# Gated expert block: the loads of experts two to four moved ahead of the first activation transposes, with the work on them re-ordered

### Which function is being tuned?

```python
def _L0_xattn_ref(hidden_states, token_ids, Wg, Wu, Wd):       # S = 4 experts, all three weights are ctx_2048
    expert_ids = jnp.minimum(tid // tokens_per_expert, E - 1)
    for e in range(E):
        g = jax.nn.silu(jnp.einsum('bsd,fd->bsf', hidden_states, Wg[e]))
        u = jnp.einsum('bsd,fd->bsf', hidden_states, Wu[e])
        y = jnp.einsum('bsf,df->bsd', g * u, Wd[e])
        out = jnp.where((expert_ids == e)[..., None], y, out)
...
def _L0_ffn_ref(x, W_base, b_base, A_s, B_s, A_r, B_r, W_router, b_router):
    base_out = jax.lax.stop_gradient(jnp.einsum('bsd,df->bsf', x, W_base) + b_base)
    shared_out = jnp.einsum('bsr,rf->bsf', jnp.einsum('bsd,dr->bsr', x, A_s), B_s)
    gates = jax.nn.softmax(jnp.einsum('bsd,de->bse', x, W_router) + b_router, axis=-1)
    topk_w, topk_i = jax.lax.top_k(gates, TOP_K)
...
x = x + jnp.tanh(g_xattn[0]) * _L0_xattn_ref(_layernorm(x, axis=-1), itok_BxS_13_99985, ctx_2048, ctx_2048, ctx_2048)
x = x + jnp.tanh(g_ffn[0]) * _L0_ffn_ref(_layernorm(x, axis=-1), L0_ffn_W_base, ...)
```

### What was edited?

SyncE's list has all loads of experts two to four ahead of `transpose_act(0)`: expert two behind the first three gathers, three and four behind the fourth (a second mark by GpSimd). On GpSimd each gather goes ahead of the root beside it, `y_scales(0)`, `(1)` and `(2)` come one item later, and the first four stores of `x2` may go from item 11 instead of 13. On ACT and DVE the squares and halves of experts two to four come behind the activations and norms of the items beside them, one half an item on DVE for experts three and four. On PE `ct_total(1)` stands behind the first `product_y` and `ct_total(3)` one item later. The exponents of the FFN weights move from iterations 8 and 9 to 10.

```diff
--- before.py
+++ after.py
@@ -339,9 +339,10 @@
             load_ct(0, 1)
             expert_of_rank += [order_of(s) for s in range(1, S)]
             sp.dma_start(br[:], b_router.partition_broadcast(P)).then_inc(br_loaded, 16)
-            sp.wait_ge(first_gathered, 1)
-            load_ct(1, 0)
-            load_ct(1, 1)
+            for s in range(1, S):
+                sp.wait_ge(first_gathered, min(s, 2))
+                load_ct(s, 0)
+                load_ct(s, 1)
 
             def transpose_h(q):
                 sp.wait_ge(h_lo_ready, q - DMA_FROM + 1)
@@ -359,16 +360,12 @@
                 sp.dma_start_transpose(h2T[l % 3][:], h2_split[l % 3][:]).then_inc(h2T_landed[l % 3], 16)
 
             transpose_act(0)
-            load_ct(2, 0)
             transpose_act(1)
-            load_ct(2, 1)
             transpose_act(2)
-            load_ct(3, 0)
+            transpose_h(5)
             transpose_act(3)
-            transpose_h(5)
-            load_ct(3, 1)
+            transpose_h(6)
             transpose_act(4)
-            transpose_h(6)
             transpose_h(7)
             for q in range(FIRST_STEADY, ITEMS):
                 transpose_act(q - 1)
@@ -491,34 +488,36 @@
             nc.gpsimd.memset(gathered_mark[:], 0.0).then_inc(first_gathered, 1)
             item_root(0)
             gather(3)
+            pool.wait_ge(first_gathered, 1)
+            nc.gpsimd.memset(gathered_mark[:], 0.0).then_inc(first_gathered, 1)
             item_root(1)
+            gather(4)
             item_root(2)
-            gather(4)
+            gather(5)
             item_root(3)
-            gather(5)
+            gather(6)
+            item_root(4)
             y_scales(0)
-            item_root(4)
-            gather(6)
+            gather(7)
             item_root(5)
-            gather(7)
+            pool.wait_ge(extra_rows_ready, 1)
+            gather(8)
             item_root(6)
             y_scales(1)
-            pool.wait_ge(extra_rows_ready, 1)
-            gather(8)
+            gather(9)
             item_root(7)
-            gather(9)
             item_root(8)
             gather(10)
             next_gather, next_store = 11, 0
             for n in range(9, ITEMS):
                 item_root(n)
-                if n == 11:
+                if n == 12:
                     y_scales(2)
                 for q in range(next_gather, min(ITEMS, next_gather + 2)):
                     gather(q)
                     next_gather = q + 1
                 for t in range(next_store, min(SUMMED, next_store + 2)):
-                    if t < 4 and n >= 13 or n >= EXTRA_AT + EXTRAS + 6 and tile_position(t) + 1 <= n - 4:
+                    if t < 4 and n >= 11 or n >= EXTRA_AT + EXTRAS + 6 and tile_position(t) + 1 <= n - 4:
                         store_x2(t)
                         next_store = t + 1
 
@@ -687,22 +686,22 @@
             silu_of(1)
             hT_hi(3)
             act_hi(1)
+            norm(4)
+            silu_of(2)
+            hT_hi(4)
+            act_hi(2)
             ct_square(1, 1)
-            silu_of(2)
-            norm(4)
-            act_hi(2)
-            hT_hi(4)
             silu_of(3)
+            norm(5)
+            act_hi(3)
+            h_hi(5)
             ct_hi(1, 0)
-            act_hi(3)
             ct_hi(1, 1)
-            norm(5)
-            h_hi(5)
             norm(6)
             h_hi(6)
-            ct_square(2, 0)
             silu_of(4)
             act_hi(4)
+            ct_square(2, 0)
             norm(7)
             h_hi(7)
             ct_square(2, 1)
@@ -718,11 +717,11 @@
                     h2_norm(q + 2 - ITEMS)
                     h2_hi(q + 2 - ITEMS)
                 if q == 6:
+                    ct_hi(2, 0)
+                if q == 7:
                     ct_square(3, 1)
-                if q == 7:
-                    ct_hi(2, 1)
                 if q == 8:
-                    ct_hi(3, 1)
+                    ct_hi(3, 0)
                 if W_SPLIT_AT <= q < W_SPLIT_AT + KC:
                     if q == W_SPLIT_AT:
                         act_e.wait_ge(w_scale_ready, 1)
@@ -733,9 +732,9 @@
                 silu_of(q)
                 act_hi(q)
                 if q == 6:
-                    ct_hi(2, 0)
-                if q == 7:
-                    ct_hi(3, 0)
+                    ct_hi(2, 1)
+                if q == 8:
+                    ct_hi(3, 1)
             nc.scalar.preload_act_table(ACT.Exp)
             h2_norm(2)
             h2_hi(2)
@@ -967,8 +966,8 @@
             transpose_h(4)
             z_lo_by_hi(3, 0)
             z_hi_by_lo(3, 0)
+            product_y(0, 0)
             ct_total(1)
-            product_y(0, 0)
             product_y(1, 0)
             pe.wait_ge(tables_ready, 1)
             keys = {q: key_of(q) for q in (4, 5)}
@@ -982,7 +981,7 @@
             for q in range(FIRST_STEADY, ITEMS):
                 key, y_key = key_of(q), key_of(q - LAG)
                 product_z(q, key)
-                if q == 6:
+                if q == 7:
                     ct_total(3)
                 product_y(q - LAG, y_key)
             next_key, last_key = key_of(ITEMS - 2), key_of(ITEMS - 1)
@@ -1298,43 +1297,42 @@
             ct_scales(0)
             first_rows(1)
             first_norm()
+            ct_lo(0, 0)
             first_rows(2)
-            ct_lo(0, 0)
             hT_lo(0)
             ct_lo(0, 1)
             hT_lo(1)
             first_rows(3)
             activate(0)
             hT_lo(2)
-            extra_rows()
+            first_rows(4)
             act_lo(0)
-            scale_tables(0)
             activate(1)
-            first_rows(4)
             hT_lo(3)
             act_lo(1)
+            scale_tables(0)
+            extra_rows()
+            first_rows(5)
             activate(2)
-            first_rows(5)
+            hT_lo(4)
             act_lo(2)
-            hT_lo(4)
+            first_rows(6)
             activate(3)
             ct_scales(1)
             scale_tables(1)
+            h_lo(5)
+            act_lo(3)
             ct_lo(1, 0)
-            act_lo(3)
             ct_lo(1, 1)
             add_product(0)
-            first_rows(6)
-            h_lo(5)
-            add_product(1)
             h_lo(6)
             activate(4)
+            add_product(1)
             first_rows(7)
             act_lo(4)
-            add_product(2)
             h_lo(7)
             first_rows(8)
-            target_tables()
+            add_product(2)
             activate(5)
 
             def tile_stats(l):
@@ -1395,12 +1393,14 @@
             for q in range(FIRST_STEADY, ITEMS):
                 if q == 6:
                     ct_scales(2)
-                if q == 7:
+                if q == 8:
                     ct_scales(3)
                 adds_extra = EXTRA_AT <= q - LAG - 1 < EXTRA_AT + EXTRAS
                 if not adds_extra:
                     add_product(q - LAG - 1)
                 act_lo(q - 1)
+                if q == 9:
+                    scale_tables(2)
                 if adds_extra:
                     h_lo(q + 2)
                     if q - LAG - 1 == EXTRA_AT:
@@ -1419,24 +1419,24 @@
                     item_aggregate(q + 3)
                 else:
                     tile_aggregate(q + 3 - ITEMS)
+                if q == 10:
+                    w_exponent()
+                activate(q)
+                if q == 6:
+                    target_tables()
+                    ct_lo(2, 0)
                 if q == 7:
-                    ct_lo(2, 0)
-                if q == 8:
                     ct_lo(2, 1)
-                    ct_lo(3, 0)
-                    w_exponent()
-                if q == 9:
-                    ct_lo(3, 1)
+                if q in (8, 9):
+                    ct_lo(3, q - 8)
+                if q == 10:
                     w_scales()
-                if q == 9:
-                    scale_tables(2)
                 if W_SPLIT_AT <= q < W_SPLIT_AT + KC:
                     w_lo(q - W_SPLIT_AT)
                 if q == W_SPLIT_AT + KC:
                     dve.wait_ge(w_hi_ready, KC + 1)
                     nc.vector.scalar_tensor_tensor(up_split[:, 1], up_stage[:], scale_of(S_UP)[0:LORA + 1], up_split[:, 0],
                                                    ALU.mult, ALU.subtract).then_inc(w_lo_ready, 1)
-                activate(q)
             add_product(ITEMS - 3)
             act_lo(ITEMS - 1)
             tile_stats(3)
```

### Where does the old version spend its time?

How to read it: one execution, slowest core, us unless ns; L and a number is a source line. 1 busy time by engine, 2 the same in 40 slices (tenths; PEclk the granted TensorE clock), 3 DMA queues, 4 the chain that set the end, 5 groups by cost and what they waited for, 6 DMA issues and landing times.

```text
span 210.7 us, 3783 instructions
## 1 busy us (share of the span) xinstructions
PE 186.1 (88%) x1061; PEld 103.3 (49%) x1061; DVE 146.6 (70%) x431; ACT 120.4 (57%) x222; POOL 115.7 (55%) x194
## 2 busy tenths in 40 slices
PE   7587979794799998959999989999999999999970
PEld 2353535331344443423444434556777777777740
DVE  4987777755557799355699776766677877876570
ACT  4757585644748732374557656725576775775420
POOL 5577655064315651885417776611577777876341
PEclk9958999999599999996999999999999999999998
DMA  4867259985837795579956999763479999998942
GB/s 99 318 196 277 54 135 147 257 200 157 163 84 174 150 136 101 138 184 176 202 100 154 198 215 223 163 133 68 60 108 137 147 110 140 139 122 133 146 68 89
DMA packets 59891, 31.62 MB, mean 150 GB/s; under 512 B 53170, under 2 KB 53170, under 8 KB 59875
## 3 DMA queue, kind: packets, MB, share of 16 engines
q1 hardware_dynamic: 55058, 18.58, 46.4%
q0 software_dynamic: 4816, 12.85, 29.6%
HBM read 10.71 MB, written 7.86 MB: 88 GB/s over the span
## 4 chain that ended last, share of the span: by engine, by line
PE 57%; DVE 14%; DMA 8%; issue 7%; ACT 6%; POOL 5%; POOLq 1%; ACTq 0%; DVEq 0%
PE ffn_b L824 6%; PE ffn_a L824 5%; PE actT_ps L842 5%; PE z_ps L842 5%; PE y_ps L842 4%; DMA actT<-act_split 4%; PE ffn_b L828 3%; DVE ct_split L1060 3%; PE z_ps L824 3%; PE ffn_a L828 3%; PE ffn_b L842 3%; PE y_ps L824 3%; PE z_ps L847 2%; DMA xg<-x_rows,row_index 2%; PE actT_ps L847 2%
## 5 line engine op out<-in xcount | busy, mean ns | idle before, releaser
L622 ACT ACTIVATE act_split<-act 128x512 f16<-128x512 f32 x19 | 11.9, 629 | 27.6 <-DVE act L1233 26.1
L545 POOL DMA_INDIRECT out<-scaled,row_index x14 | 22.4, 1601 | 9.2 <-ACT scaled L668 4.6
L440 POOL TENSOR_SCALAR var_eps<-item_stats_t 128x1 f32<-128x1 f32 x19 | 8.5, 449 | 34.0 <-DVE item_stats_t L1202 33.7
L471 POOL DMA_INDIRECT xg<-x_rows,row_index x19 | 19.5, 1029 | 5.0 <-issue 3.6
L842 PE MATMUL actT_ps<-ct_split,actT 128*128 (+1 forms) x72 | 18.7, 407 | 2.0 <-DMA actT<-act_split 1.7
L630 ACT ACTIVATE h<-xg,item_centre,item_rstd 128x512 f32<-128x512 f32 x18 | 14.5, 807 | 9.4 <-POOL item_centre L450 9.4
L824 PE MATMUL ffn_a<-w_split,hT 128*128 128x316 f16 x88 | 18.7, 296 | 0.0
L483 POOL DMA_INDIRECT out<-xg,row_index x14 | 16.1, 1153 | 4.2 <-issue 1.9
L824 PE MATMUL ffn_b<-w_split,hT 128*128 128x314 f16 x88 | 18.4, 296 | 0.0
L842 PE MATMUL y_ps<-ct_split,actT 128*128 (+1 forms) x72 | 17.3, 383 | 0.0
L527 POOL TENSOR_SCALAR var_eps<-stats 128x1 f32<-128x1 f32 x16 | 8.2, 512 | 16.5 <-DVE stats L1205 16.5
(11 more groups left out here) (241 smaller groups left out, 475.4 us busy)
## 6 DMA issues: line engine op xcount, KB each, us to landing
ct_stage<-ct SPq DMA_DIRECT2D x8, 512.0 KB, 4.7
w_stage<-w_ffn SPq DMA_DIRECT2D x4, 315.0 KB, 4.3
hT<-h_split SPq DMA_TRANSPOSE x30, 3.9
xg<-x_rows,row_index POOLq DMA_INDIRECT x19, 4.0
actT<-act_split SPq DMA_TRANSPOSE x19, 4.5
out<-xg,row_index POOLq DMA_INDIRECT x16, 2.7
up_stage<-w_up SPq DMA_DIRECT2D x1, 224.0 KB
out<-scaled,row_index POOLq DMA_INDIRECT x14
```

The source lines that it names most:

```text
L471: nc.gpsimd.indirect_dma_start(cols(xg, q), None, x, bass.IndirectOffsetOnAxis(row_index[:, q:q + 1], 0)).then_inc(x_landed[q], 16)
L545: nc.gpsimd.indirect_dma_start(out, bass.IndirectOffsetOnAxis(row_index[:, q:q + 1], 0), scaled[t % 3][:], None, compute_op=ALU.add).then_ ...
L622: nc.scalar.activation(act_split[q % 2][:, 0:D], act[:], ACT.Copy).then_inc(act_hi_ready, 1)
```

### How fast was the old version?

| what | before |
|---|---|
| median time (range of 3) | 212.91 us (211.37 to 212.97) |
| the profiled execution: own time, span in the profile | 212.56 us, 210.7 us |
| busy PE, DVE, ACT, POOL | 88%, 70%, 57%, 55% of the span |
| mean granted clock of PE, share of full speed | 0.955 |
| busiest of 40 slices of the span, data moved by DMA | 318 GB/s |

### What was expected?

PE was taken to set the pace from 20 to 135 us, its waits adding to the end. Gains of 5.9, 3.3 and smaller ones, together up to 11 us, less 5.5 put back, left 5.9: 207.0 us, range 203.0 to 212.0.

### Did it help?

The edit saved 3.7% of the run time.

| | before | after |
|---|---|---|
| median time | 212.94 us | 204.55 us (204.12 to 205.25, 4 runs) |
| ratio, 95% interval | | 0.963 (0.957 to 0.969) |
| profiled execution: span | 210.7 us | 203.4 us |
| busy PE, DVE, ACT, POOL | 88%, 70%, 57%, 55% | 91%, 72%, 59%, 57% |
| mean granted clock of PE | 0.955 | 0.966 |

The account below looks back on a forecast made before the run.

Parts of the forecast that it names:

- first reason: PE's 3.9 us wait at ct_total(2), 50 us: expert three's load is issued late; loading earlier frees about 5.9 us.
- The second reason: PE's 2.44 us wait at 95 us, from GpSimd standing at y_scales(2) for DVE's tables; moving these frees 3.3 us.
- What was to come back: 5.5 us put back for crowded DVE from 70 to 80 us and early loads beside gathers, ahead of first actT.
- a wait of 1.4 us at `product_y(1)`: PE's 1.4 us wait for actT(1) may shrink, as no load then runs beside it.

### Why was the prediction right in the time and wrong in its first reason?

**The main cause.** The kernel went from 212.9 to 204.6 us (ratio 0.963, 0.957 to 0.969) because the fixed lists of ACT, DVE, SyncE and GpSimd were put in another order, not because the experts were loaded sooner. With the loads of experts two to four moved forward alone the kernel took 0.9986 (0.9933 to 1.0038) of its time; with the whole change but the loads in their old places it took 0.9624 (0.9525 to 0.9724). The late part of the change, which is the later y_scales(2) with earlier tables and later FFN exponents, gave 0.978 alone (0.969 to 0.987); the rest of the change, with that part undone, gave 0.989 (0.980 to 0.999).

**The step that failed: the wait at ct_total(2) comes from the place of the load.** The prediction held that PE waits there for 3.9 us because the load of expert three's second half is issued late, and that loading it earlier gives 5.9 us. In the trace of before the load was issued at 32.4 us and had landed by 40.2 us, while its square ran on ACT at 52.69 us, behind norm(7), which waited for GpSimd's root of item 7. In the kernel with only the loads moved, the data lay there by 27.4 us, the square ran at 51.23 us and PE waited 4.0 us. The Trainium skill, Perfetto Trace Analysis, section "Tensor Engine Instruction (MATMUL, LD_WEIGHTS)", says that ACT, DVE and GpSimd take their work strictly first in, first out; by that rule a square that is ready waits for the norm in front of it, and the trace agrees: the square ran 12.5 us after its data had landed, and right behind the norm. The prediction named the load without comparing its landing with the start of the square, though both were in the trace.

**What held that stretch instead: a chain of places in the lists.** Here z(6) is `product_z(6)`, the first matmuls of item 6, and likewise for the others. With the square alone put ahead of norm(7) ct_total(2)'s wait fell from 3.9 to 0.6 us, but z(6) then waited 2.8 us for its transposed h, whose transpose was issued at 49.7 us behind that of an activation, though its input was ready at 45.3 us; the ratio was 0.996 (0.990 to 1.002). With the transposes of h ahead as well, and y_scales(2) later, z(6) started at 52.1 us and ct_total(3) waited 3.2 us (ratio 0.984, 0.974 to 0.994). With that total one item later too, the wait was gone and the ratio 0.973 (0.967 to 0.979). Four kinds of small moves, with no load moved, gave 2.7 of the 3.7 per cent. In the changed kernel the wait at ct_total(2) has not gone, as the prediction had it, but fallen to 2.05 us. z(6) is 5.8 us earlier (53.52 for 59.33 us) through several smaller waits: 1.9 us less at ct_total(2), 1.5 less where item 4 is transposed on PE (its norm now stands earlier in ACT's list), and 1.4 less at `product_y(1)`.

**The second reason, y_scales(2), held, and about in its size.** The prediction gave 3.3 us to a 2.44 us wait on the transposed h of item 12 and the slow matmuls behind it, and led it back to GpSimd, which stood at y_scales(2) for DVE's tables. From z(6) to z(13) the changed kernel takes 38.57 us, before 42.75: 4.2 us. Moved alone by one root, y_scales(2) took that wait away and gave 0.986 (0.978 to 0.995), 2.9 us of 212.9; with the DVE side as well the ratio was 0.978, 4.7 us. The two intervals overlap, so what the DVE side adds is less sure. What the traces show of it: in the changed kernel with the late part undone, the exponents of the FFN weights ran for 1.8 us ahead of the last half of expert four, and z(10) waited 1.96 us, where the changed kernel has 0.81. No run moved the exponents by themselves.

**What was to come back.** The prediction took off 5.5 us for early loads beside gathers and for a crowded DVE. The loads cost nothing that the ratios show. DVE was indeed busy 9.67 of 10 us from 70 to 80 us, and PE ran 9.19 of them, where before it ran 9.73, so little more than 0.5 us was lost there. What did come back is 2.2 us from z(13) to y(17), of which 1.93 us are a wait of `product_y(14)` on its transposed activation. That transpose took 6.1 us to land, where those of the kernel before took 3.2 to 3.4 us from 100 to 116 us. From 110 to 114 us the DMA engines had a share of 1.13 (the time of the packets over that of the engines, which can pass 1), where before had 0.69; but with the late part alone it was 1.08, and `product_y(14)` did not wait. The wait is in the changed kernel (1.93 us), in it with the loads back (0.91) and in it with the late part undone (2.19), and in none of the seven others. So it comes neither with the loads nor with the late part; whether the earlier stores or the order of the transposes make it was not tried.

**How far the time was luck.** The forecast of 207.0 us came within 2.5 us, but not for its reasons. Its largest term, 5.9 us, belonged to loads that gave nothing, and z(6) came 5.8 us earlier by new lists for the first items, to which the prediction gave no gain. That the two sizes agree is luck. The term that was wrong in its size is the loss: 5.5 us were taken off and 2.2 came back.

**The activation transposes.** The prediction had a wait of 1.4 us at `product_y(1)` that might shrink as no load runs beside the transpose. It is gone in the changed kernel, and with the loads alone moved, where the transpose landed in 4.2 us and not 7.7. But it also came and went with the loads in their old places and all lists the same up to there. It was 1.4 us in the kernel before, 1.8 with y_scales(2) alone moved and 1.1 with the late part alone. It was gone in the three kernels that have the square of expert three moved, though ACT runs that square some 10 us later; with the square alone moved the transpose landed in 5.5 us. Why is open, so the loads cannot claim this gain.

### What carries over to other kernels?

Before a wait is put down to a late transfer, compare the time at which the transfer landed with the start of the instruction that uses it: where the data lay ready, look at what stands in front in that engine's list. Such a list is a chain: putting one link right brings up the next (2.8 us at z(6), then 3.2 us at the next total), so a single move may measure as nothing (0.996) while four kinds together give 2.7%. And a gain in an early stage is only kept where the later stages let it through: with the late part undone, 7.4 us won at z(6) were 2.8 us at y(17) in the one trace taken.

### What did the runs show of the hardware?

The clock that PE was granted did not follow the length of the idle time ahead of it alone. A wait of 2.05 us at ct_total(2) was followed by eight matmuls in 3.23 us in the changed kernel, with a mean granted clock of 0.70 of full speed from 50 to 55 us; the same wait of 2.06 us in the same place, in the changed kernel with the loads back, was followed by 1.89 us and a clock of 1.00 (windows, first the changed kernel; the clock is the third number from the end):

```profile
50.00:55.00 5.00, 5.00 (x17) 1.94 (x16) 2.15 (x8) 4.04 (x6) 1.45 (x3) 0.70 0.39 93
```

```profile
50.00:55.00 5.00, 5.00 (x25) 2.27 (x24) 3.21 (x10) 4.70 (x7) 1.71 (x4) 1.00 0.82 109
```

That is 1.3 us of difference at one point between kernels that have the same ratio within their intervals. With the late part undone both came in one trace: 2.06 us idle at ct_total(2) were followed by 1.89 us, and 1.96 us idle at z(10) by 3.54 us. With 3.9 us idle the slow matmuls came in each of the four traces that have this wait (3.57, 3.57, 3.57 and 3.28 us).
